# Rope on head halves held in separate tiles, rope tables built one stage earlier, and q/k/v row normalisation on ScalarE, in a fused MoE / attention / MoE block

## The chip, the cores and the metric

One core of a Trainium2 chip runs the whole kernel. The metric is device time in microseconds (us) of one execution; lower is better. Three runs of the kernel before gave 2362.2 us as median (2358.91 to 2364.97).

## The reference, cut to what matters

The block works on x of 2 x 2048 rows of 256 numbers and applies three layers, all in float32:

```python
x = x + 0.5 * ffn(layernorm(x))      # 8 experts, top 2, capacity 1280 rows each
x = x + attn(layernorm(x))           # 16 heads of 16
x = x + 0.5 * ffn(layernorm(x))      # the same experts again
```

In the attention layer q, k and v are `x @ w_qkv + b_qkv`. The last 1369 of the 2048 rows of q and k are rotated per head (rope): with the head's 16 numbers split into a first half x1 and a second half x2 of 8 each, `x * cos + concat(-x2, x1) * sin`. The rows ahead of them stay as they are, which is the same as cos = 1 and sin = 0. Softmax over all 2048 keys, the product with v and a projection follow.

## The kernel before, in words

The kernel is one straight program in six stages, each a block with a barrier at its end, so that no engine enters a stage before all have left the one ahead: `route(0)`, `experts(0)`, `qkv`, `attention`, `route(1)`, `experts(1)`. Each engine's order is written out by hand. Engines meet through semaphores; a queue never overtakes itself, so what stands behind a waiting instruction on an engine waits too.

**Routing** (`route`, L398) takes chunks of 512 rows. VectorE (DVE) normalises and picks two experts per row, and GpSimd (POOL) issues 16 indirect DMAs per chunk, L577, that scatter the rows into expert slots. Its block ends when the last scatter has landed.

**Experts** (`experts`, L726) runs eight experts; the rows come back through indirect DMAs that add into the residual in DRAM (L943, POOL), and the block ends when the last of them has landed. In the first of the two calls it has side work, `prepare` (L247): it loads w_qkv and reorders its columns (L283), loads the bias, and, at the end of the stage, makes the rope tables `cosT` and `sinT`: DVE spreads the cos and sin rows over the heads (L298), TensorE (PE) transposes (L307), ScalarE (ACT) copies out of PSUM (L314), in eight groups of 512 columns. SP loads the weights of experts 0 and 1 for the third layer at the end of the stage too (L781).

**The q/k/v stage** (`qkv`, L974 to L1165) is what the change is mostly about. It takes the 4096 rows in eight chunks of 512 (`c`), two buffers each. For one chunk:

- SP loads the rows (L998); DVE takes mean and variance, two chunks ahead (`stats`, L1119); POOL turns the variance into 1/std (`norm_rstd`, L353: L356 adds epsilon, L358 raises to -0.5).
- DVE subtracts the mean and scales, four tiles of 128 x 256 (`norm_apply`, L360, L365), into `xn`.
- PE transposes `xn` into the PSUM tile `pT` (`norm_turn`, L369, eight transposes), and ACT copies that to `xT` (`norm_evacuate`, L377, L379).
- PE makes four projection groups f = 0 to 3 (L1039; f = 0, 1 are q, f = 2, 3 are k; in each group 8 heads, the first halves of the heads on partitions 0 to 63, the second halves on 64 to 127) into two alternating PSUM banks `pQ`, and two groups of v (L1050, here V0 and V1). Its order in a chunk is f0, f1, V0, f2, V1, the transposes of the next chunk, f3.
- DVE does the rope of each group (L1123): L1130 makes `ta` = (q + bias) * cos, 128 x 512, and L1133 twice makes `tb` = (other half + bias) * sin, 64 x 512, reading the other half's partitions. It also adds the bias of v (L1157).
- POOL adds `ta` and `tb` to `tr` (`add`, L1087); ACT rounds `tr` to the high part (`high`, L1071); POOL subtracts to get the low part (`lowest`, L1091), two items later; SP stores both parts to `qk_parts` in DRAM (L1013).

ACT's order over the items k = 0 to 3 of a chunk is set in its `body` (L1073). Ahead of `high` of item 3 it evacuates the next chunk's transposes:

```python
for k in range(ITEMS):
    n = ITEMS * i + k
    if k % FT == 3 and not (last and k >= FT):
        evacuate(2 * i + k // FT + 1, 1 - k // FT)
    high(n, k % RING, 2 * i + k // RING)
```

So the next chunk's `xT` is copied only after `high` of item 2, and that waits for POOL's sum of item 2. When all stores of chunks 0 to 5 have landed, SP issues `load_parts(0)` (L950), the loads of the first two heads, ahead of the stores of chunks 6 and 7; when these loads have landed, PE and DVE make the first 16 tiles of score maxima (L970, L1163), and the stage ends.

**Attention** (`attention`, L1168) works on 16 pairs of heads. At its start SP issues the next loads and eight small DMAs (L1244), then the rows of maxima (L1235) that the first scores (L1295) wait for. The exponentials go to four buffers `pt`.

## Time and profile before

| | |
|---|---|
| median of 3 runs | 2362.2 us (2358.91 to 2364.97) |
| the profiled execution | 2359.29 us |
| its span, first to last instruction | 2357.2 us |
| mean granted TensorE clock | 0.950 of full speed |
| busy, share of the span | PE 89%, DVE 83%, ACT 56%, POOL 23% |
| `route(0)` and `experts(0)` | 0 to 391.86 us of the span |
| `qkv` | 391.86 to 557.4 us |
| `attention` | 557.4 us to about 1945 us |
| `route(1)` and `experts(1)` | to 2357.2 us |

Every time of the profile is counted in microseconds from the first instruction of this one execution. The busy shares are means over stages with different limits, so they are read stage by stage. A line number names the source line of an instruction, or that of a helper. PE's ends are modelled, so the distance from one start to the next is the surer number there.

### The profile page before, as it was taken

The page shows a single profiled execution, that of the slowest core. Times are in us where ns is not written, and L with a number is a line of the kernel's source. Part 1 is how long each engine was busy: PE and PEld are TensorE (multiplying, and loading weights), DVE is VectorE, ACT ScalarE, POOL GpSimd, SP SyncE. Part 2 cuts the span into 40 slices and gives each one's busy share as a digit, 9 for nine tenths or more (in the row PEclk, how much of TensorE's full clock was granted, in tenths as well). Part 3 has the DMA queues.
Part 4 walks back from the last instruction along what each step waited for, and adds up shares of the span by engine and source line. Part 5 has one row for each costly group of instructions (what it writes and reads, how often), then busy time and mean ns, then how long its engine had stood idle before and what let it go on. Part 6 is the DMA issues. An engine that isn't in the chain of part 4 may idle for free. (4 is left out here: it accounts for less than half of the span.)

```text
span 2357.2 us, 41886 instructions
## 1 busy us (share of the span) xinstructions
PE 2089.3 (89%) x16849; PEld 1170.8 (50%) x16849; DVE 1963.9 (83%) x3742; ACT 1319.9 (56%) x1445; POOL 549.1 (23%) x596
## 2 busy tenths in 40 slices
PE   4379997777999999999999999999999995639998
PEld 3369995443333333333333333333333334539998
DVE  5557775988899999999999999999999925747775
ACT  2223332210577777777777777777777781223332
POOL 5745553662000000000000000000000002645554
PEclk9999997985799999999999999999999997769999
DMA  7624455232000100000000010000001013524443
GB/s 251 220 65 121 121 127 154 107 134 99 2 30 13 38 32 9 36 33 20 23 33 29 14 37 33 8 36 33 21 23 35 13 42 110 174 71 101 114 112 61
DMA packets 99299, 161.01 MB, mean 68 GB/s; under 512 B 15524, under 2 KB 70116, under 8 KB 95972
## 3 DMA queue, kind: packets, MB, share of 16 engines
q1 hardware_dynamic: 78980, 124.35, 15.6%
q0 software_dynamic: 17664, 27.41, 6.0%
q10 hardware_dynamic: 2464, 6.60, 0.7%
q8 instruction: 133, 2.18, 0.4%
q14 instruction: 58, 0.48, 0.1%
HBM read 94.15 MB, written 67.85 MB: 69 GB/s over the span
## 5 line engine op out<-in xcount | busy, mean ns | idle before, releaser
L1376 DVE TENSOR_REDUCE mx<-pM 128x1 f32<-128x512 f32 x2032 | 1274.8, 684 | 37.9 <-PE pM L970 37.2
L1363 ACT ACTIVATE pt<-pS 128x1024 f32<-128x1024 f32 x1024 | 1049.3, 1025 | 323.7 <-PE pS L1295 317.0
L1311 PE MATMUL pOv<-pt,vh 128*32 128x256 f32 x8192 | 656.7, 392 | 15.8 <-ACT oe L1353 12.9
L970 PE MATMUL pM<-hk,hq 48*128 48x512 f32 x2032 | 589.6, 509 | 11.9 <-DVE mx L1376 3.4
L970 PEld LDWEIGHTS pM<-hk,hq 48*128 48x128 f32 x2032 | 237.5, 187 | 462.0 <-DVE mx L1376 440.4
L1295 PE MATMUL pS<-hq,hk 50*128 50x512 f32 x2048 | 459.3, 403 | 0.0
L1311 PEld LDWEIGHTS pOv<-pt,vh 128*32 128x32 f32 x8192 | 162.4, 108 | 390.7 <-issue 209.8
L1431 POOL CAST mp<-mx 128x16 fp32r<-128x16 f32 x32 | 6.3, 196 | 1289.9 <-DVE mx L1384 1289.9
L854 ACT ACTIVATE hfe<-pHe,b1ce 128x640 f32<-128x640 f32 x128 | 101.9, 796 | 266.4 <-issue 194.1
L1295 PEld LDWEIGHTS pS<-hq,hk 50*128 50x128 f32 x2048 | 223.9, 188 | 16.9 <-issue 16.5
L577 POOL DMA_INDIRECT slots<-rowsr,destr x128 | 127.4, 996 | 50.1 <-issue 37.3
L379 ACT ACTIVATE xTr<-pTr 128x1024 f32<-128x1024 f32 x16 | 16.4, 1024 | 152.8 <-PE pTr L374 152.8
L897 DVE TENSOR_TENSOR ybe<-pOe,B 128x256 f32<-128x256 f32 x80 | 33.8, 422 | 79.7 <-PE pOe L818 79.7
L818 PE MATMUL pOe<-W2se0hi,hide0hi 128*128 128x256 f32 x320 | 91.9, 287 | 0.5 <-DVE hide0lo L889 0.5
L818 PE MATMUL pOe<-W2se1hi,hide1hi 128*128 128x256 f32 x320 | 91.9, 287 | 0.4 <-DVE hide1lo L889 0.4
L818 PE MATMUL pOe<-W2se0hi,hide0lo 128*128 128x256 f32 x320 | 90.5, 283 | 0.0
L818 PE MATMUL pOe<-W2se1hi,hide1lo 128*128 128x256 f32 x320 | 90.5, 283 | 0.0
L818 PE MATMUL pOe<-W2se0lo,hide0hi 128*128 128x256 f32 x320 | 90.5, 283 | 0.0
L818 PE MATMUL pOe<-W2se1lo,hide1hi 128*128 128x256 f32 x320 | 90.5, 283 | 0.0
L1039 PE MATMUL pQ<-xTq,wqk 128*128 128x512 f32 x128 | 72.4, 707 | 19.9 <-ACT xTq L379 19.9
L943 POOL DMA_INDIRECT resid<-Ye,XEe x40 | 71.7, 1792 | 66.2 <-issue 45.5
L943 POOL DMA_INDIRECT out<-Ye,XEe x40 | 71.6, 1789 | 66.4 <-issue 45.0
(159 smaller groups left out, 2705.1 us busy)
## 6 DMA issues: line engine op xcount, KB each, us to landing
W<-L_ffn_w SPq DMA_DIRECT2D x32, 1024.0 KB, 8.0
qk_parts<-spl SPq DMA_DIRECT2D x32, 512.0 KB, 2.8
XEe<-slots SPq DMA_DIRECT2D x16, 645.0 KB, 4.3
hq<-qk_parts SPq DMA_DIRECT2D x32, 256.0 KB
hk<-qk_parts SPq DMA_DIRECT2D x32, 256.0 KB
attn<-oe SPq DMA_DIRECT2D x64, 128.0 KB
slots<-empty ACTq DMA_DIRECT2D x8, 645.0 KB, 10.8
XR<-L_attn_x SPq DMA_DIRECT2D x8, 512.0 KB, 5.3
```

The costliest lines, as they stand in the source:

```text
L379: nc.scalar.activation(nb.xT[q][:], nb.pT[:], ACT.Copy).then_inc(nb.xT_ready, 1)
L577: nc.gpsimd.indirect_dma_start(out=slots, out_offset=bass.IndirectOffsetOnAxis(ap=dest[q][:, k, j:j + 1], axis=0), in_=rows[q][:, k, j, :] ...
L818: ins = nc.tensor.matmul(pO[:, (SLOT_TILES * q + j) % 2, 0:D], hid[b][:, f, j * P:(j + 1) * P], W2s[a][:, f, :], start=(f == 0 and n == 0) ...
L854: nc.scalar.activation(hf[f % HRING][:].rearrange("p (h c) -> p h c", h=2), pH[:, f % 2, :, 0:HH], ACT.Gelu, bias=b1c[q][:, f:f + 1]).then ...
L897: nc.vector.tensor_tensor(out=y[:], in0=pO[:, (SLOT_TILES * q + j) % 2, 0:D], in1=B2[q][:], op=ALU.add).then_inc(o_out, 1)
L943: nc.gpsimd.indirect_dma_start(out=resid[m], out_offset=bass.IndirectOffsetOnAxis(ap=XE[q][:].bitcast(I32)[:, j, D + 1:D + 2], axis=0), in ...
L970: return nc.tensor.matmul(bank, q[r:r + QROWS, t * P:(t + 1) * P], k[r:r + QROWS, j * CHUNK:(j + 1) * CHUNK], start=True, stop=True)
L1039: ins = nc.tensor.matmul(pQ[:, f % 2, :], wqk[:, k, f * P:(f + 1) * P], nb.xT[q][:, k, :], start=(k == 0), stop=(k == KD - 1))
L1295: ins = nc.tensor.matmul(pS[:, g, e, :], hk[r // 2][SIDE * e:SIDE * e + MROWS, u * P:(u + 1) * P], hq[r // 2][SIDE * e:SIDE * e + MROWS, c ...
L1311: ins = nc.tensor.matmul(pO[32 * j:32 * (j + 1), cols], vh[r // 2][:, u, e, :], pt[u % RING][:, g, e, cols], start=(u == 0 and part == 0), ...
L1363: nc.scalar.activation(pt[u % RING][:, g], pS[:, g], ACT.Exp, scale=DH ** -0.5).then_inc(exped, 1)
L1376: nc.vector.tensor_reduce(out=mx4[q][:, s:s + 1], in_=pM[:, bank[s], :], axis=AX.X, op=ALU.max).then_inc(m_reduced, 1)
```

## The change

The tile of a projection group now holds one half of all 16 heads: f = 0 the first halves of q, f = 1 the second halves, f = 2 and 3 the same of k. `pQ` has four banks, one for each group, and DVE does the rope of a pair of groups in four operations of 128 x 512, none of which crosses partitions; a pair is begun when both of its groups are made. The tables become four, in one tile `big` (cos of either half, -sin, sin), made at the end of `route(0)` in 16 groups. The normalisation of the rows moves from DVE to ACT (`shift_apply`), with POOL making -mean/std as well (`shift_rstd`, four small operations where there were two). `big` later serves as attention's `pt`, and two of the ring's four `spl` buffers lie in the second weight buffer, whose load moves from the end of `experts(0)` to the start of attention. SP's loops in `qkv` are written out. The cut diff:

```diff
+            def vector(dve):
+                dve.wait_ge(tab_loaded, 64)
+                for g in range(GROUPS):
+                    n, s, sign = SOURCES[g // 4]
+                    t0 = 4 * (g % 4)
+                    if g >= 2:
+                        dve.wait_ge(wide_turned, g - 1)
+                    src = tab[:, n, t0:t0 + 4, s * HALF:(s + 1) * HALF].unsqueeze(2).to_broadcast([P, 4, H, HALF])
+                    dst = wide[:, g % 2].rearrange("p t (h d) -> p t h d", h=H)
+                    nc.vector.tensor_scalar(dst, src, sign, None, ALU.mult).then_inc(wide_made, 1)
...
+        def shift_rstd(pool, nb, c, q):
+
+            hold(pool, nb.stats, c + 1, passed[1])
+            nc.gpsimd.tensor_scalar(nb.nm[q][:], nb.mv[q][:, :, 0], -1.0, None, ALU.mult)
+            nc.gpsimd.tensor_scalar(nb.ve[q][:], nb.mv[q][:, :, 1], EPS, None, ALU.add).then_inc(nb.ve_made, 1)
+            pool.wait_ge(nb.ve_made, c + 1)
+            nc.gpsimd.tensor_tensor(out=nb.rs[q][:], in0=nb.ve[q][:], in1=mhalf[:], op=ALU.pow).then_inc(nb.rs_made, 1)
+            pool.wait_ge(nb.rs_made, c + 1)
+            nc.gpsimd.tensor_tensor(out=nb.nm[q][:], in0=nb.nm[q][:], in1=nb.rs[q][:], op=ALU.mult).then_inc(nb.rstd, 1)
+
+        def shift_apply(act, nb, c, q):
+            wait(act, nb.turned, c - 1)
+            act.wait_ge(nb.rstd, c + 1)
+            for j in range(CT):
+                ins = nc.scalar.activation(nb.xn[q][:, j, :], nb.x[:, c * CT + j, :], ACT.Identity,
+                                           bias=nb.nm[q][:, j:j + 1], scale=nb.rs[q][:, j:j + 1])
             ins.then_inc(nb.normed, 1)
...
+                    if not project:
+                        tables.vector(dve)
...
-                        for q in range(2):
-                            sp.wait_ge(o_out, SLOT_TILES * (NE - 1 + q))
-                            load_weights(sp, q, q)
+                        sp.wait_ge(o_out, SLOT_TILES * (NE - 1))
+                        load_weights(sp, 0, 0)
...
-                spl = [sb(scope, f"spl{r}", [P, PARTS, CHUNK], F32R) for r in range(RING)]
-                pQ = ps(scope, "pQ", [P, 2, CHUNK])
+                spl = [sb(scope, f"spl{r}", [P, PARTS, CHUNK], F32R)[:] for r in range(2)]
+                spl += [W1[1][:, r].rearrange("p (a t) -> p a t", a=PARTS).bitcast(F32R) for r in range(2)]
+                pQ = ps(scope, "pQ", [P, FT, CHUNK])
...
                             for f in range(FT):
                                 if f == 3 and not (last and q):
                                     turn(c + 1, 1 - q)
-                                wait(pe, q_read, FT * c + f - 1)
+                                if f % 2 == 0:
+                                    wait(pe, q_read, FT * (c - 1) + f + 2)
                                 for k in range(KD):
-                                    ins = nc.tensor.matmul(pQ[:, f % 2, :], wqk[:, k, f * P:(f + 1) * P], nb.xT[q][:, k, :],
+                                    ins = nc.tensor.matmul(pQ[:, f, :], wqk[:, k, f * P:(f + 1) * P], nb.xT[q][:, k, :],
                                                            start=(k == 0), stop=(k == KD - 1))
                                 ins.then_inc(q_made, 1)
...
+                            if k % FT == 1 and not (last and k >= FT):
+                                shift_apply(act, nb, 2 * i + k // FT + 1, 1 - k // FT)
                             if k % FT == 3 and not (last and k >= FT):
                                 evacuate(2 * i + k // FT + 1, 1 - k // FT)
                             high(n, k % RING, 2 * i + k // RING)
-                    pair_loop(act, None, lambda: evacuate(0, 0), body, NCH // 2)
+                    def head():
+                        shift_apply(act, nb, 0, 0)
+                        evacuate(0, 0)
+                    pair_loop(act, None, head, body, NCH // 2)
...
-                                norm_rstd(pool, nb, 2 * i + k // FT + 1, 1 - k // FT)
+                                shift_rstd(pool, nb, 2 * i + k // FT + 1, 1 - k // FT)
...
-                        dve.wait_ge(q_made, n + 1)
-                        wait(dve, summed, n - 1)
-                        cs = cosT[:, bass.ds(qc * CHUNK, CHUNK)]
-                        sn = sinT[:, bass.ds(qc * CHUNK, CHUNK)]
-                        nc.vector.scalar_tensor_tensor(out=ta[k % 2][:], in0=pQ[:, f % 2, :], scalar=bqk[:, f:f + 1], in1=cs,
-                                                       op0=ALU.add, op1=ALU.mult)
-                        for a, b in ((0, 64), (64, 0)):
-                            ins = nc.vector.scalar_tensor_tensor(out=tb[k % 2][a:a + 64, :], in0=pQ[b:b + 64, f % 2, :],
-                                                                 scalar=bqk[b:b + 64, f:f + 1], in1=sn[b:b + 64, :],
-                                                                 op0=ALU.add, op1=ALU.mult)
-                        ins.then_inc(q_read, 1)
+                        p = (k // 2) % 2
+                        dve.wait_ge(q_made, n + 2)
+                        wait(dve, summed, n - 2)
+                        at = slice(qc * CHUNK, (qc + 1) * CHUNK)
+                        for s in range(2):
+                            own, other = f + s, f + 1 - s
+                            nc.vector.scalar_tensor_tensor(out=ta[p][:, s], in0=pQ[:, own, :], scalar=bqk[:, own:own + 1],
+                                                           in1=big[:, s, at], op0=ALU.add, op1=ALU.mult)
+                            nc.vector.scalar_tensor_tensor(out=tb[p][:, s], in0=pQ[:, other, :], scalar=bqk[:, other:other + 1],
+                                                           in1=big[:, 2 + s, at], op0=ALU.add, op1=ALU.mult).then_inc(q_read, 1)
 
                     def head():
                         stats(0, 0, 0)
                         stats(1, 1, 0)
-                        norm_apply(dve, nb, 0, 0)
 
                     def body(i, last):
                         for k in range(ITEMS):
                             n = ITEMS * i + k
                             q, f = divmod(k, FT)
                             c = 2 * i + q
-                            more = not (last and q)
                             if f == 3 and not last:
                                 stats(c + 2, q, i + 1)
-                            rope(n, k, 2 * (i % 2) + q)
-                            if f == 1 and more:
-                                norm_apply(dve, nb, c + 1, 1 - q)
+                            if f % 2 == 0:
+                                rope(n, k, 2 * (i % 2) + q)
...
                             load_parts(sp, 1, hq[1], hk[1], hd_loaded[1])
+                            load_weights(sp, 1, 1)
```

## Rows read from the trace of the kernel before

**Rows 1.** Windows by stretch; columns: length, busy (instructions) per engine, PE clock, DMA share, GB/s

```profile
391.86:557.40 165.54, 117.34 (x336) 63.53 (x336) 130.29 (x224) 27.58 (x41) 93.92 (x83) 0.82 0.38 137
...
90.00:119.00 29.00, 6.18 (x34) 5.48 (x34) 10.53 (x71) 5.16 (x5) 22.08 (x23) 1.00 0.34 118
```

**Rows 2.** Windows of single chunks of the q/k/v stage, same columns

```profile
420.90:437.54 16.64, 13.10 (x40) 6.95 (x41) 16.00 (x27) 3.43 (x5) 11.32 (x10) 0.90 0.34 126
...
505.43:522.51 17.08, 13.07 (x41) 7.29 (x41) 15.11 (x21) 3.43 (x5) 11.30 (x10) 0.90 0.36 131
```

**Rows 3.** DVE's groups, 404.11 to 522.51 (seven chunks); busy us, mean ns

```profile
L1133 DVE SCALAR_TENSOR_TENSOR tb<-pQ,bqk,sinT 64x512 f32<-64x512 f32 x56 | 42.0, 750 | 0.8
L365 DVE TENSOR_SCALAR xnq<-XR,mvq,rsq 128x256 f32<-128x256 f32 x28 | 24.0, 918 | 0.2
```

**Rows 4.** PE's timeline, chunks 0, 1, 6, 7: start, length, what [idle before]

```profile
404.11 6.25 PE L1039 MATMUL pQ<-xTq,wqk 128*128 128x512 f32 x8 [1.11 <-ACT xTq L379]
410.19 1.89 PE L1050 MATMUL pV<-wv,xTq 128*128 128x256 f32 x8
...
420.90 3.78 PE L1039 MATMUL pQ<-xTq,wqk 128*128 128x512 f32 x8 [2.78 <-ACT xTq L379]
...
505.43 5.08 PE L1039 MATMUL pQ<-xTq,wqk 128*128 128x512 f32 x8 [2.89 <-ACT xTq L379]
510.35 1.89 PE L1050 MATMUL pV<-wv,xTq 128*128 128x256 f32 x8
512.08 1.88 PE L1039 MATMUL pQ<-xTq,wqk 128*128 128x512 f32 x4
513.79 1.89 PE L1050 MATMUL pV<-wv,xTq 128*128 128x256 f32 x8
516.80 1.09 PE L374 MATMUL pTq<-ident,xnq 128*128 128x128 f32 x8 [1.12 <-DVE xnq L365]
517.73 1.88 PE L1039 MATMUL pQ<-xTq,wqk 128*128 128x512 f32 x4
522.51 6.78 PE L1039 MATMUL pQ<-xTq,wqk 128*128 128x512 f32 x8 [2.89 <-ACT xTq L379]
```

**Rows 5.** Timeline: from rope of one group to the next chunk's first projection

```profile
422.92 0.75 DVE L1130 SCALAR_TENSOR_TENSOR ta<-pQ,bqk,cosT 128x512 f32<-128x512 f32 x1 [0.28 <-PE pQ L1039]
...
448.94 0.73 DVE L1130 SCALAR_TENSOR_TENSOR ta<-pQ,bqk,cosT 128x512 f32<-128x512 f32 x1
...
453.12 1.01 ACT L379 ACTIVATE xTq<-pTq 128x1024 f32<-128x1024 f32 x1
...
454.18 5.11 PE L1039 MATMUL pQ<-xTq,wqk 128*128 128x512 f32 x8 [2.89 <-ACT xTq L379]
```

**Rows 6.** POOL's groups, 404.11 to 522.51

```profile
L1087 POOL TENSOR_TENSOR tr<-ta,tb 128x512 f32<-128x512 f32 x27 | 34.6, 1281 | 47.6 <-DVE tb L1133 47.0
...
L358 POOL TENSOR_TENSOR rsq<-veq,mhalf 128x4 f32<-128x4 f32 x6 | 6.2, 1038 | 0.5
L356 POOL TENSOR_SCALAR veq<-mvq 128x4 f32<-128x4 f32 x6 | 1.3, 225 | 0.0
```

**Rows 7.** ACT's groups that are nearest to the new operation, whole span

```profile
L854 ACT ACTIVATE hfe<-pHe,b1ce 128x640 f32<-128x640 f32 x128 | 101.9, 796 | 266.4 <-issue 194.1 <-PE pHe L805 70.9 <-DVE hide0lo L889 1.4
...
L859 ACT ACTIVATE W2se1hi<-W 128x256 fp32r<-128x256 f32 x64 | 26.1, 408 | 0.0
```

**Rows 8.** Timeline at the ends of experts(0), route(0) and the kernel

```profile
386.88 0.60 ACT L314 ACTIVATE sinT<-pOe 128x512 f32<-128x512 f32 x1 [0.25 <-PE pOe L307]
...
391.87 1.80 POOL L1103 MEMSET hk<- 32x2048 f32 x1 [9.77 <-POOLq L728]
...
126.59 0.31 POOL L275 MEMSET tab<- 128x256 f32 x1 [7.69 <-POOLq L400]
...
2349.74 1.55 POOL L943 DMA_INDIRECT out<-Ye,XEe  x1 [1.33 <-DVE Ye L900]
```

**Rows 9.** Timeline at the end of the q/k/v stage and the first scores

```profile
514.96 1.31 POOL L1091 TENSOR_TENSOR spl<-tr,spl 128x512 fp32r<-128x512 f32 x1
...
543.69 0.80 PE L970 MATMUL pQ<-hk,hq 48*128 48x512 f32 x2 [7.52 <-DMA hk<-qk_parts]
...
598.94 1.11 PE L1295 MATMUL pS<-hq,hk 50*128 50x512 f32 x2
```

More of the change, by code:

```diff
@@ L306, in tensor @@
                     for j in range(4):
-                        last = nc.tensor.transpose(prep.banks[g % 2][:, j * P:(j + 1) * P], wide[:, g % 2, j, :], ident[:])
+                        last = nc.tensor.transpose(bank[:, g % 2, j * P:(j + 1) * P], wide[:, g % 2, j, :], ident[:])
                     last.then_inc(wide_turned, 1)
             def scalar(act):
-                for g in range(8):
+                for g in range(GROUPS):
                     act.wait_ge(wide_turned, g + 1)
-                    dst = (cosT, sinT)[g // 4][:, (g % 4) * CHUNK:(g % 4 + 1) * CHUNK]
-                    nc.scalar.activation(dst, prep.banks[g % 2], ACT.Copy).then_inc(tab_written, 1)
@@ L315, in scalar @@
-                act.wait_ge(tab_written, 8)
-            prep.sync, prep.gpsimd, prep.vector, prep.tensor, prep.scalar = sync, gpsimd, vector, tensor, scalar
+                    dst = big[:, g // 4, (g % 4) * CHUNK:(g % 4 + 1) * CHUNK]
+                    nc.scalar.activation(dst, bank[:, g % 2, :], ACT.Copy).then_inc(tab_written, 1)
+                act.wait_ge(tab_written, GROUPS)
+            tables.sync, tables.gpsimd, tables.vector, tables.tensor, tables.scalar = sync, gpsimd, vector, tensor, scalar
@@ L457, in _ @@
                                 load(2 * i + q, q, i)
+                        tables.sync(sp)
                         quarter = N // 4
@@ L568, in _ @@
                     pair_loop(act, None, head, body, NCH // 2)
+                    if not project:
+                        tables.scalar(act)
                 @block.gpsimd
@@ L591, in head @@
                         norm_rstd(pool, nb, 1, 1)
+                        if not project:
+                            tables.gpsimd(pool)
                         pool.wait_ge(slots_ready, 16 * NE * (m + 1))
@@ L723, in _ @@
                     pair_loop(dve, steps, head, body, NCH // 2)
+                    if not project:
+                        tables.vector(dve)
         def experts(m):
@@ L751, in experts @@
                 block = scope.enter_context(nc.Block())
-                if prep:
-                    prep.banks = [pO[:, g, :] for g in range(2)]
                 GROUPS = [(0, 2), (2, 4), (4, 5)]
@@ L1001, in _ @@
                         load(q, q, 0)
-                    with sp.Fori(1, NCH // 2) as i:
+                    for i in range(1, NCH // 2):
                         for q in range(2):
@@ L1173, in attention @@
                 RING = 4
-                pt = [sb(scope, f"pt{r}", [P, 2, 2, CHUNK]) for r in range(RING)]
+                pt = [big[:, r].rearrange("p (g e t) -> p g e t", g=2, e=2) for r in range(RING)]
                 vh = [sb(scope, f"vh{q}", [P, KT, 2, 32]) for q in range(2)]
```

119 lines of the change are left out of this document (60 added, 59 removed).

## The prediction

> **What bounds the kernel now.** I read the page first: no engine is the bound of the whole span, so the stages are read one by one. The change works almost only inside the q/k/v stage, which lasts 165.5 us with DVE busy 130.3, PE 117.3 and POOL 93.9 us [rows 1]. The windows of single chunks say more: chunk 1 takes 16.64 us and keeps DVE busy for 16.00 of them, chunk 6 takes 17.08 us and keeps it busy for 15.11 [rows 2]. In the first, DVE is the bound. In the second it has 2 us to spare, and something else ends last. PE's timeline shows it: every chunk's first projection waits for `xT` from ACT, 2.78 to 2.89 us each time, and after that pause f0 and f1 take 3.78 us in chunk 1, 5.08 in chunk 6 and 6.78 in chunk 7 [rows 4]. So PE restarts at 1.2 GHz in some chunks and at 2.4 GHz in others; the granted clock of both chunk windows is 0.90 [rows 2]. `xT` is late because of ACT's order: the evacuation at 453.12 stands behind the rounding of item 2, and from DVE's start on the rope of f2 (448.94) to PE's next f0 (454.18) pass 5.24 us [rows 5]. That return path is the second bound, close behind DVE. The reader is to see two limits nearly level: taking one away is worth only the distance to the other.
>
> **The change, part by part.**
>
> *DVE.* In seven chunks the `tb` operations take 42.0 us and the normalisation 24.0 us [rows 3]. A 128 x 512 rope operation takes 0.75 us [rows 5], as long as one of 64 x 512 (0.750), so half of `tb` goes, 3.0 us a chunk, and all of the normalisation, 3.4 us a chunk. DVE falls from 15.1 to 16.0 us to about 9 us a chunk and is no bound any more.
>
> *POOL.* Eight additions and subtractions of 1.28 us, one power of 1.04 and one small operation of 0.23 [rows 6] make 11.5 us a chunk; two more small ones make 12.0. That lies beside the rest while a chunk takes over 12 us.
>
> *The return path.* The rope of the pair f2, f3 now begins when f3 is made, and PE makes f3 after the next chunk's transposes. But the evacuation of those transposes still stands behind the rounding of item 2, which waits for POOL's sum, which waits for this rope. Before, only f2 was on that path, and PE made V1, the transposes and f3 while it ran. Now PE has nothing left to do: after f3 comes the next chunk's f0, which waits for `xT`. So the chunk becomes one serial circle. PE's part at 2.4 GHz: a projection group 1.71 us (512.08 to 513.79), a v group 1.73 (510.35 to 512.08), the transposes 0.93 (516.80 to 517.73) [rows 4]; four, two and one of them are 6.84 + 3.46 + 0.93 = 11.2 us. The transposes wait for ACT's normalisation: f1 ends at 3.42 after f0's start, rope of the first half is done 0.31 + 1.5 later, then the sum 1.28, the rounding 0.63, and four operations on 128 x 256. No ACT row has two per-partition operands; the bounds are the plain copy of 128 x 256, 0.408, and the larger operation with one such operand, 0.796 [rows 7]. I take 0.46, near the copy, whose size it has; with ACT's overlap of 0.09 that is 1.57, so they end at 8.7 us, while PE is there at 8.6: a wait of 0.2 (up to 1.5 at 0.796). The way back: 0.31 from f3's end to DVE (422.92 against f0's end at 420.90 + 1.71), then the 5.24 us of before less one `tb` of 0.75, together 4.8 us [rows 4, 5]. Sum: 11.2 + 0.2 + 4.8 = 16.2 us at full clock, against 16.64 and 17.08 now.
>
> By the Trainium skill ("ScalarE: Activation LUTs", What ACT_TABLE_LOAD costs) an activation takes 186 ns + 0.833 ns an element and each per-partition operand adds 93 ns, so this one would take an estimated 0.585 us; the trace agrees for the plain copy (0.408 against 0.40) and for the one with one operand (0.796 against 0.81), and shows none with two. By that price the wait would be 0.65 us and the total 2.7 us higher, 2373.9.
>
> *PE's clock.* The pause before f0 grows from 2.89 to 4.8 us. Nothing in the trace shows a pause that long followed by a restart at full speed: after 2.78 us once, f0 and f1 ran in 3.78; after 2.89 us, they took 5.08 four times and 6.78 once [rows 4]; at the stage's start, after a longer rest, f0 and f1 took 6.08 to V0's start. The restart is now on the circle, so each slow one is paid in full: between 1.3 (5.08 - 3.78) and 3.0 us (6.78 - 3.78). I take the middle, 2.15, as the pause is longer than all of these. A chunk then takes 18.4 us.
>
> *Chunk by chunk.* Chunk 0 restarts cold: 16.2 + 6.08 - 3.42 = 18.9 us against 16.79 (404.11 to 420.90), +2.1. Chunks 1 to 5: 5 x 18.4 = 92.0 against 84.5 (420.90 to 505.43), +7.5. In chunk 6 the end of the stage is set: POOL's last subtraction for chunk 5 (ends 516.27, 10.8 us after f0) releases the store, and with it the loads, 27.4 us later the first score maxima at 543.69 [rows 9]. Afterwards that subtraction comes 2.15 + 3.73 + four rope operations (3.0, the second half's sum) + its sum and its own 1.28 each, about 12.5 us after f0: +1.7. The loads themselves, chunk 7 and the 16 maxima lie behind or beside this as before.
>
> *The stage's head.* Two POOL operations of 0.23 with their waits, and ACT's 1.57 for DVE's 1.38: +0.7. A table load for the new function is excluded by no row; it would come once, and I take none.
>
> *The end of experts(0).* The tables end at 387.48 and the next stage begins at 391.87, 9.77 us after POOL's last scatter instruction [rows 8]. So the landing of the scatters ended last, not the tables; dropping these saves nothing by itself. But the weights of expert 1 no longer load at that moment. After route(0) the same step takes 7.69 us, and from the kernel's last scatter (ends 2351.29) to the end of the span pass 5.9 [rows 8]. That bounds the gain at 2.1 to 3.9 us; I take 3.0.
>
> *The tables in route(0).* POOL issues scatters until 118.9 us and the next stage begins at 126.59, while DVE is busy for 10.5 of the 29 us before 119 [rows 1, 8]. So some 18 + 7 us are free. Each of 16 groups costs four transposes, at 1.2 GHz 1.1 us (what eight take at 2.4, 1.09 [rows 4]): 17.6 us. They are hidden by the scatters; a group would have to cost 1.5 us to show. The small bias loads in experts(0), now four for eight, wait under the first matmuls: nothing.
>
> *The moved weight load.* It stands on SP ahead of the eight small DMAs and the rows of maxima for the first scores. Those scores start at 598.94 with no wait before them [rows 9]. I take 0 and allow 0 to 3 us: it is 2 MB ahead of them in one queue.
>
> **Sum.** -3.0 + 0.7 + 2.1 + 7.5 + 1.7 = +9.0 us. The profiled execution took 2359.3 us, so 2368.3 on its count; the median of the runs is 2362.2, 2.9 higher, and the forecast for a median is 2371.2 us.
>
> **The rivals.**
>
> *The clock holds (not slower).* If PE restarts at 2.4 GHz in each chunk, a chunk takes 16.2 us: chunks 1 to 5 give -3.4 in place of +7.5, chunk 6 -0.4 in place of +1.7, the sum is -4.0 and the time 2358.2. It decides at a restart cost of 0.67 us a chunk, f0 and f1 in 4.45 us: below that the change is not slower. For it: chunk 1 after 2.78 us. Against it: every pause of 2.89 us. Chance 0.22.
>
> *POOL is the bound (clearly faster).* If `xT` of the next chunk is not tied to this chunk's rope, for instance because I misread the order on ACT or PE, POOL's 12.1 us set the pace, and the clock has no pause to fall in: 5 x 12.1 against 84.5 is -24.0, chunk 0 -2.0, chunk 6 -0.4, with the ends -28.7, 2333.5. Against it stands the written order. Chance 0.06.
>
> *It costs more.* Restarts at the last chunk's price, 3.0 us: 6 x 0.85 more, 2376.3; with a normalisation at 0.796 on ACT, up to 1.3 us a chunk more, and a late start of attention, up to 3, 2387. Chance 0.17.
>
> *The forecast*, restarts of 1.3 to 2.7 us: 0.55.
>
> **How the numbers follow.** About 0.3%, 7.1 us, is what a measurement of this kernel can tell from no change. Slower by more needs a restart cost over 1.8 us, or a dearer normalisation; that is two thirds of the forecast and all of the dearer rival, 0.34 + 0.17, and 0.03 more as the two costs taken at nothing (moved load, table load) can only add: 0.54. Faster by more: the second rival and a little, 0.08. The rest, 0.38, is no change. The range leaves out the second rival and the dearest corner: 2356 to 2382.
>
> **What would show it.** Right: chunks of about 18 us in PE's timeline; a pause before f0 of nearly 5 us, released by ACT's `xTq`, that by the rounding of item 2, that by POOL's sum, that by a rope which starts 0.3 us after f3; DVE busy near 9 of each chunk; f0 and f1 over 5 us after the pause; the q/k/v stage begun near 389 and longer by some 12 us. Wrong: f0 and f1 in 3.8 us after such pauses (first rival), or no pause and chunks of 12 us (second), or table groups after POOL's last scatter has landed.

## The result, and the profile after

The changed kernel takes 2379.5 us (median of 5 runs, 2376.2 to 2385.8), the kernel before 2361.0 (5 runs, 2358.3 to 2365.0): a ratio of 1.0083, 95% interval 1.0063 to 1.0104. It is slower by 18.5 us. The profiled spans are 2377.7 and 2357.2 us, 20.5 apart. Their parts, by the stages' marks in the two timelines:

| from, to | before | after | difference | forecast |
|---|---|---|---|---|
| start to SP's first load for q/k/v | 391.86 | 389.19 | -2.7 | -3.0 |
| to f0 of chunk 0 | 12.25 | 13.44 | +1.2 | +0.7 |
| chunk 0 | 16.79 | 19.14 | +2.3 | +2.1 |
| chunks 1 to 5 | 84.53 | 92.98 | +8.5 | +7.5 |
| f0 of chunk 6 to the first maxima | 38.26 | 40.29 | +2.0 | +1.7 |
| to the first scores | 55.25 | 57.93 | +2.7 | 0 |
| first scores to attention's last output | 1345.8 | 1353.2 | +7.4 | 0 |
| to the end | 412.5 | 411.5 | -1.0 | 0 |

The windows of the q/k/v stage and of two of its chunks (columns as in [rows 1, 2], to which they answer):

```profile
389.19:568.78 179.59, 123.16 (x336) 65.79 (x337) 77.11 (x160) 42.71 (x73) 96.61 (x99) 0.80 0.34 126
...
459.18:477.28 18.10, 13.37 (x40) 7.33 (x40) 8.33 (x19) 5.29 (x9) 11.61 (x13) 0.88 0.30 116
477.28:496.64 19.36, 14.63 (x41) 7.83 (x41) 8.34 (x19) 5.30 (x9) 11.60 (x13) 0.85 0.28 108
```

DVE fell from 15 to 16 us a chunk to 8.3, and the chunk grew from 16.9 to 18.7 us (mean of chunks 1 to 6). No engine is busy for more than 76% of it. PE's timeline, chunks 0, 1 and 5 to 7 ([rows 4]):

```profile
402.63 6.42 PE L1072 MATMUL pQ<-xTq,wqk 128*128 128x512 f32 x8 [1.11 <-ACT xTq L410]
...
421.77 5.39 PE L1072 MATMUL pQ<-xTq,wqk 128*128 128x512 f32 x8 [4.42 <-ACT xTq L410]
...
496.64 5.40 PE L1072 MATMUL pQ<-xTq,wqk 128*128 128x512 f32 x8 [4.42 <-ACT xTq L410]
...
507.51 1.09 PE L405 MATMUL pTq<-ident,xnq 128*128 128x128 f32 x8 [0.31 <-ACT xnq L396]
508.44 1.88 PE L1072 MATMUL pQ<-xTq,wqk 128*128 128x512 f32 x4
...
514.75 6.68 PE L1072 MATMUL pQ<-xTq,wqk 128*128 128x512 f32 x8 [4.42 <-ACT xTq L410]
534.15 5.40 PE L1072 MATMUL pQ<-xTq,wqk 128*128 128x512 f32 x8 [4.42 <-ACT xTq L410]
```

Each chunk has a pause of 4.42 us, where [rows 4] had 2.89 at most, and after it f0 and f1 take 5.4 us in one chunk and 6.6 to 6.7 in the next, by turns, instead of 3.78. What fills the pause is the way back, seen in the timeline of all engines from chunk 5's normalisation to chunk 6 ([rows 5]):

```profile
505.40 2.06 ACT L396 ACTIVATE xnq<-XR,nmq,rsq 128x256 f32<-128x256 f32 x4
...
510.37 0.75 DVE L1171 SCALAR_TENSOR_TENSOR ta<-pQ,bqk,big 128x512 f32<-128x512 f32 x1 [4.97 <-PE pQ L1072]
...
511.85 1.27 POOL L1126 TENSOR_TENSOR tr<-ta,tb 128x512 f32<-128x512 f32 x1 [3.33 <-DVE tb L1173]
...
513.15 0.63 ACT L1104 ACTIVATE W<-tr 128x512 fp32r<-128x512 f32 x1 [5.17 <-POOL tr L1126]
...
513.69 1.01 ACT L410 ACTIVATE xTq<-pTq 128x1024 f32<-128x1024 f32 x1
```

DVE starts when PE has made f3, POOL sums when DVE has done half of the rope, ACT rounds that sum, and only then evacuates `xTq`, for which PE waits: from 510.37 to f0 at 514.75 pass 4.4 us in which the engines work one after another and PE not at all.

SP's timeline at the stage's start and at attention's start, and PE's first maxima and scores ([rows 8, 9]):

```profile
389.19 10.81 SPq L1030 DMA_DIRECT2D XR<-resid  x6
...
581.37 19.86 SPq L172 DMA_DIRECT2D B<-L_ffn_b  x1
601.27 8.81 SPq L1280 DMA_DIRECT2D slots<-meta  x8
610.12 1.46 SPq L1270 DMA_DIRECT2D hq<-mt  x2
```
```profile
555.04 0.80 PE L999 MATMUL pQ<-hk,hq 48*128 48x512 f32 x2 [8.61 <-DMA hk<-qk_parts]
...
612.97 0.80 PE L1332 MATMUL pS<-hq,hk 50*128 50x512 f32 x2 [1.98 <-DMA hq<-mt]
```

The third transfer of the moved weight load holds SP for 19.86 us, and the row maxima go out at 610.12 us, 30.4 us after SP has issued the last load of the heads (579.70). The first scores, which [rows 9] shows without a wait, now wait 1.98 us for them. In the kernel before, SP had already been held at this place, by the eight small transfers alone:

```profile
568.57 21.31 SPq L1244 DMA_DIRECT2D slots<-meta  x8
592.87 47.23 SPq L1235 DMA_DIRECT2D hq<-mt  x3
```

There the row maxima went out 24.3 us after the last load of the heads (568.53). So the move makes them 6.1 us later, not 20.

### The profile page after: what moved, and what is told of

It is laid out like the page before. It is cut to its first block and busy times, and to the rows that moved or that the text cites. A ratio compares the mean times of both kernels' runs of the same rounds, so it can differ in the third digit from the quotient of the medians.

```text
span 2377.7 us, 41819 instructions
## 1 busy us (share of the span) xinstructions
PE 2109.0 (89%) x16881; PEld 1180.0 (50%) x16881; DVE 1913.6 (80%) x3678; ACT 1340.3 (56%) x1485; POOL 550.7 (23%) x612
## 3 DMA queue, kind: packets, MB, share of 16 engines
q1 hardware_dynamic: 78980, 124.35, 15.5%
## 5 line engine op out<-in xcount | busy, mean ns | idle before, releaser
L1413 DVE TENSOR_REDUCE mx<-pM 128x1 f32<-128x512 f32 x2032 | 1274.7, 684 | 48.1 <-PE pM L999 47.3
L1400 ACT ACTIVATE big<-pS 128x1024 f32<-128x1024 f32 x1024 | 1049.6, 1025 | 333.5 <-PE pS L1332 327.7
L1348 PE MATMUL pOv<-big,vh 128*32 128x256 f32 x8192 | 660.6, 394 | 15.8 <-ACT oe L1390 12.9
L999 PE MATMUL pM<-hk,hq 48*128 48x512 f32 x2032 | 591.8, 511 | 11.6 <-DVE mx L1413 3.5
L1348 PEld LDWEIGHTS pOv<-big,vh 128*32 128x32 f32 x8192 | 162.7, 108 | 392.6 <-issue 214.0
L1072 PE MATMUL pQ<-xTq,wqk 128*128 128x512 f32 x128 | 78.0, 755 | 32.1 <-ACT xTq L410 32.1
L1171 DVE SCALAR_TENSOR_TENSOR ta<-pQ,bqk,big 128x512 f32<-128x512 f32 x32 | 23.9, 746 | 88.6 <-PE pQ L1072 88.6
```

What stands on the lines that cost most here:

```text
L999: return nc.tensor.matmul(bank, q[r:r + QROWS, t * P:(t + 1) * P], k[r:r + QROWS, j * CHUNK:(j + 1) * CHUNK], start=True, stop=True)
L1072: ins = nc.tensor.matmul(pQ[:, f, :], wqk[:, k, f * P:(f + 1) * P], nb.xT[q][:, k, :], start=(k == 0), stop=(k == KD - 1))
L1348: ins = nc.tensor.matmul(pO[32 * j:32 * (j + 1), cols], vh[r // 2][:, u, e, :], pt[u % RING][:, g, e, cols], start=(u == 0 and part == 0), ...
L1400: nc.scalar.activation(pt[u % RING][:, g], pS[:, g], ACT.Exp, scale=DH ** -0.5).then_inc(exped, 1)
L1413: nc.vector.tensor_reduce(out=mx4[q][:, s:s + 1], in_=pM[:, bank[s], :], axis=AX.X, op=ALU.max).then_inc(m_reduced, 1)
```

## The experiments

Three questions: is the pause, and the restart after it, really what lengthens the chunk; what would the change be worth without them; and what makes attention 7.4 us longer. The medians of the kernel before on the chips used were 2363.6 (e1 to e4), 2361.8 (e5 to e8), 2365.5 (e9, e10) and 2364.0 us (e11).

### e1: xTq evacuated earlier

```diff
-                            if k % FT == 3 and not (last and k >= FT):
+                            if k % FT == 2 and not (last and k >= FT):
                                 evacuate(2 * i + k // FT + 1, 1 - k // FT)
```

> The changed kernel, with ACT's copy of the next chunk's xTq placed ahead of the rounding of item 2 instead of item 3. Theory (a circle through ACT's order, plus the clock's restart): PE no longer waits for the rope of items 2 and 3, so the 4.42 us pause ahead of f0 goes, f0 and f1 take 3.8 us in every chunk instead of 5.4 to 6.6, and POOL's 12.1 us or PE's 11.5 us set a chunk: 12.3 to 13 us instead of 18.7. Seven chunk steps save 40 to 45 us: 2335 to 2341 us. Rival (ACT's own work is what the chunk waits for: four normalisations of 2.06 us behind item 0's rounding): PE then waits 2 to 4 us ahead of the turn, the clock still falls, and a chunk stays at 16 us or more: 2360 us or above. Rival (PE's clock alone, whatever the pause): f0 and f1 stay over 5 us, about 2370 us.

Measured: 2361.1 us, ratio 1.0008 (0.9986 to 1.0029). That is the first rival; the theory's 2335 to 2341 us is missed. PE's timeline:

```profile
447.14 1.10 PE L405 MATMUL pTq<-ident,xnq 128*128 128x128 f32 x8 [3.80 <-ACT xnq L396]
448.07 7.01 PE L1072 MATMUL pQ<-xTq,wqk 128*128 128x512 f32 x12
...
463.91 1.09 PE L405 MATMUL pTq<-ident,xnq 128*128 128x128 f32 x8 [3.66 <-ACT xnq L396]
```

The pause ahead of f0 is gone and has come back ahead of the transposes, 3.8 us, behind ACT's normalisation; f3, f0 and f1 run together in 7.01 us, still partly at half clock. A chunk takes 16.7 us (429.35 to 512.82 for five). So there are two circles, one just inside the other: the second goes from the rope of f0 and f1 over POOL and the rounding of item 0 to the normalisation.

### e2: PE kept busy in the pause

```diff
                             c = 2 * i + q
+                            if not (isinstance(c, int) and c == 0):
+                                wait(pe, q_read, FT * (c - 1) + 2)
+                                for d in range(4):
+                                    nc.tensor.matmul(pQ[:, 0, :], wqk[:, 0, 0:P], nb.xT[1 - q][:, 0, :], start=True, stop=True)
                             pe.wait_ge(nb.xT_ready, c + 1)
```

> The changed kernel, with four matmuls of no use (0.94 us each, 3.8 us in all) on PE in the pause ahead of each chunk's f0, written to a bank that f0 overwrites. The output does not depend on them. Theory (the pause costs twice: its own length, and the half clock after it): the pause as such stays, filled; f0 and f1 then take 3.8 us instead of 5.4 and 6.6, a chunk takes 16.2 to 16.6 us instead of 18.7, seven chunk steps save 15 us: 2362 to 2367 us, that is the time of the kernel before within 0.3%. Rival (the restart costs nothing on the path, another engine ends the chunk anyway): 18.7 us a chunk and 2379 us, or, as the added matmuls delay f0, later still.

```profile
446.92 1.09 PE L405 MATMUL pTq<-ident,xnq 128*128 128x128 f32 x8 [0.32 <-ACT xnq L396]
449.57 3.60 PE L1068 MATMUL pQ<-xTq,wqk 128*128 128x512 f32 x8
454.17 3.70 PE L1076 MATMUL pQ<-xTq,wqk 128*128 128x512 f32 x8 [1.00 <-ACT xTq L410]
```

In this timeline L1068 is the added work, and f0 and f1 (L1076) take 3.70 us in every chunk after the first. A chunk takes 16.43 us (437.74 to 519.87 for five), and the first maxima come at 541.15, 13.9 us sooner than in the changed kernel. The mechanism is as the theory has it: a pause on the circle costs its length, and 2.3 us of slow restart on top (18.7 against 16.43 us a chunk). The time, 2368.6 us (ratio 1.0010, 0.9991 to 1.0028), lies 2 us above the theory's range. The profiled execution, one of 2375.3 us, lost its gain in attention, which had 56 us at half clock (table under e11); the other executions have no timeline.

### e3: the weights loaded later

```diff
                             load_parts(sp, 1, hq[1], hk[1], hd_loaded[1])
-                            load_weights(sp, 1, 1)
...
                             max_to_rows(x + 1, (r + 1) % CYCLE)
+                        if isinstance(x, int) and x == 0:
+                            load_weights(sp, 1, 1)
```

> The changed kernel, with expert 1's weights loaded on SP after the first two sets of row maxima of the attention instead of ahead of them. Theory: SP's issue of the third of these transfers took 19.9 us and held the eight small transfers and the row maxima behind it; without it the first scores come 2.7 us sooner after the stage's end, 2376 to 2378 us. Rival (it also slows attention, which took 7.4 us more than before between its first scores and its end): 2367 to 2371 us. Rival (the first scores wait for PE's maxima or for the clock, not for SP): 2379 us, no gain at all.

SP's and PE's timeline:

```profile
578.85 21.70 SPq L1279 DMA_DIRECT2D slots<-meta  x8
603.32 1.45 SPq L1270 DMA_DIRECT2D hq<-mt  x2
```
```profile
609.40 1.11 PE L1333 MATMUL pS<-hq,hk 50*128 50x512 f32 x2
```

The row maxima go out 6.8 us sooner, 0.9 of it because the stage ends sooner. The first scores start without a wait, 55.26 us after the first maxima (554.14 to 609.40) where the changed kernel took 57.93: 2.7 us, as the theory has it. The time is 2372.7 us, ratio 1.0045 (1.0025 to 1.0065), between the theory's range (from 2376) and the first rival's (to 2371). In the profiled execution most of what is more than 2.7 us is attention, 1348.8 us for 1353.2 with 12.5 us less at half clock; e11 shows that the changed kernel has such executions without this edit too.

### e4: the rows normalised on DVE

```diff
-                            if k % FT == 1 and not (last and k >= FT):
-                                shift_apply(act, nb, 2 * i + k // FT + 1, 1 - k // FT)
...
+                            if f == 1 and not (last and q):
+                                norm_apply(dve, nb, c + 1, 1 - q)
```

> The changed kernel, with the rows for q, k and v normalised on DVE again (1.4 us for four, behind item 1) and POOL's two further small operations gone; rope, tables and weights as in the change. Theory (ACT's normalisation costs PE only the 0.31 us wait ahead of the turn, the rest is the circle through the rope): 0.3 to 0.5 us a chunk, 2 to 4 us in all, 2375 to 2378 us; the 4.4 us pause and the 5.4 to 6.6 us of f0 and f1 stay. Rival (ACT's 2.06 us and its place behind item 0's rounding are what lengthened the chunk): 1.4 to 2 us a chunk or more, 2365 to 2370 us.

Measured: 2383.8 us, ratio 1.0079 (1.0057 to 1.0100). Theory and rival both fell: the chunk got longer, 20.4 us (439.99 to 542.23 for five). DVE's timeline at the stage's head and in a chunk, and PE's:

```profile
396.90 1.38 DVE L378 TENSOR_SCALAR xnq<-XR,mvq,rsq 128x256 f32<-128x256 f32 x4
...
469.25 4.22 DVE L378 TENSOR_SCALAR xnq<-XR,mvq,rsq 128x256 f32<-128x256 f32 x4
```
```profile
460.36 6.22 PE L1072 MATMUL pQ<-xTq,wqk 128*128 128x512 f32 x8 [4.42 <-ACT xTq L410]
...
473.54 1.09 PE L405 MATMUL pTq<-ident,xnq 128*128 128x128 f32 x8 [1.79 <-DVE xnq L378]
```

The same four operations take 1.38 us where POOL has only small ones and 4.22 us beside POOL's sums (POOL's timeline is busy from 468.10 to 473.33). The expectation took the price of the head into the loop; [rows 3] had the loop's price, 918 ns each. So the transposes wait 1.79 us for DVE where they wait 0.31 for ACT. By the Trainium skill ("GPSIMD Engine Reference", 1. Specifications) POOL's SBUF interfaces are shared with VectorE, with contention for VectorE operations that run in a two-port mode or have two SBUF inputs. The two rows agree with shared interfaces, but no run here shows in which mode these operations ran, or separates this from other causes.

So, within the change, the normalisation on ACT gains 1.7 us a chunk (18.7 against 20.4). The times alone do not show it, as the ratios 1.0083 and 1.0079 agree within their intervals; at equal half clock (table under e11) e4's profile is 8.8 us longer. The pause of 4.42 us is there with the normalisation on DVE as well, so the normalisation on ACT is not what makes it. No run has the new rope without the rest of the change.

### e5: the normalisation two chunks ahead, and e6: with weights and reciprocal moved

```diff
-                            if k % FT == 1 and not (last and k >= FT):
-                                shift_apply(act, nb, 2 * i + k // FT + 1, 1 - k // FT)
-                            if k % FT == 3 and not (last and k >= FT):
+                            if k % FT == 3 and not last:
+                                shift_apply(act, nb, 2 * i + k // FT + 2, k // FT)
+                            if k % FT == 2 and not (last and k >= FT):
                                 evacuate(2 * i + k // FT + 1, 1 - k // FT)
...
-                            if k % FT == 0 and not (last and k >= FT):
-                                shift_rstd(pool, nb, 2 * i + k // FT + 1, 1 - k // FT)
+                            if k % FT == 2 and not last:
+                                shift_rstd(pool, nb, 2 * i + k // FT + 2, k // FT)
...
-                            if f == 3 and not last:
+                            if f == 1 and not last:
                                 stats(c + 2, q, i + 1)
```

The heads of ACT and POOL also do chunk 1's normalisation.

> The changed kernel, with xTq evacuated ahead of item 2's rounding as in e1_evacuate_earlier, and everything that the normalisation needs made a chunk sooner: DVE's statistics behind the first rope, POOL's reciprocal root ahead of item 2's sum, ACT's normalisation ahead of item 3's rounding, each for the chunk after next. In e1_evacuate_earlier the pause moved from f0 to the turn, 3.8 us there, behind a normalisation at 16.8 us a chunk. Theory (two circles, one behind the other, and nothing else): both waits go, POOL's 12.1 us set the pace, 12.1 to 13 us a chunk, f0 and f1 in 3.8 us; the first scores' maxima come 38 to 44 us sooner than in the changed kernel, near 511 to 517 us in the profile, and the time is 2330 to 2342 us. Rival (a third limit lies just under the second, the stores of the parts or POOL's lag): 14.5 to 16 us a chunk, 2345 to 2358 us.

Measured: 2332.1 us, ratio 0.9881 (0.9866 to 0.9895), as the theory has it. Windows of two chunks, and PE's timeline:

```profile
439.99:451.83 11.84, 11.46 (x40) 6.82 (x40) 8.06 (x19) 5.29 (x9) 11.53 (x13) 1.00 0.46 178
463.67:475.52 11.85, 11.46 (x40) 6.83 (x40) 8.33 (x19) 5.29 (x9) 11.54 (x13) 1.00 0.47 178
```
```profile
460.54 1.04 PE L405 MATMUL pTq<-ident,xnq 128*128 128x128 f32 x8
461.41 1.88 PE L1072 MATMUL pQ<-xTq,wqk 128*128 128x512 f32 x4
463.67 3.70 PE L1072 MATMUL pQ<-xTq,wqk 128*128 128x512 f32 x8 [0.38 <-ACT xTq L410]
...
514.56 0.79 PE L999 MATMUL pQ<-hk,hq 48*128 48x512 f32 x2 [16.60 <-DMA hk<-qk_parts]
```

A chunk takes 11.85 us with PE and POOL both busy for 97% of it, the granted clock is 1.00, and the first maxima come at 514.56, 40.5 us sooner than in the changed kernel. The change did make this room; two places in the order of ACT, POOL and DVE kept it from being used.

> e5_norm_two_ahead, with expert 1's weights loaded after the first row maxima as in e3_weights_later, and the denominators' reciprocal made on DVE after its last maxima instead of between two of them. Theory: the sum of the three, e5's time less 3 us for the weights and less the 0 to 8 us that PE runs at half clock after the reciprocal's 1.2 us pause, depending on the execution: 2325 to 2336 us. Rival (the half clock in attention comes from elsewhere): as e5 less 3 us at most, and 1.2 GHz near 1880 us of the span in its profile.

e6 adds the edits of e3 and e7. Measured: 2327.7 us, ratio 0.9861 (0.9847 to 0.9875), the fastest here, 34 us under the kernel before and inside the theory's range; its interval overlaps that of e5, so the time does not decide between theory and rival. The first scores start 2.8 us sooner than in e5 (570.05 for 572.84), and there is no half clock near the reciprocal.

### e7: the reciprocal later

DVE makes the attention's reciprocals one unit later, behind its last maxima, and SP stores them one unit later (`UNITS - 3` becomes `UNITS - 2`, `UNITS - 2` becomes `UNITS - 1`).

> The changed kernel, with the denominators' reciprocal alone moved behind DVE's last maxima, where PE does not wait for it. Theory (half of attention's added 7.4 us and of its spread from run to run is the half clock after that 1.2 us pause, which some executions have and some have not, before the change as well): no half clock near 1885 us in any profile, attention near 1346 to 1349 us from first scores to last output, median 2372 to 2376 us. Rival (the 7.4 us belong to the change, its tables or its transfers): attention stays near 1353 us, 2379 us.

What it aims at, in the changed kernel's timelines of DVE and PE, and its windows around it and at the attention's start:

```profile
1882.59 1.75 DVE L1457 RECIPROCAL den<-den 128x256 f32<-128x256 f32 x1
```
```profile
1884.94 0.49 PE L999 MATMUL pM<-hk,hq 48*128 48x512 f32 x1 [1.20 <-DVE mx L1413]
```
```profile
1886.50:1902.00 15.50, 15.50 (x88) 5.06 (x86) 9.20 (x15) 7.46 (x8) 0.00 (x0) 0.50 0.08 25
613.00:628.00 15.00, 15.00 (x80) 5.45 (x80) 8.93 (x14) 8.06 (x8) 0.00 (x0) 0.50 0.00 1
```

PE waits 1.20 us, once, and then runs at half clock for 15.5 us. Measured in e7: 2376.0 us, ratio 1.0058 (1.0046 to 1.0070). There is no fall near 1885 us, as the theory has it, and the median lies at the upper end of its range. But there are 30 us at half clock at the attention's start, and 1350.3 us from first scores to last output, which is neither the theory's 1346 to 1349 nor the rival's 1353.

Two profiles without a fall (e6, e7) would not prove that the reciprocal makes it, as five of the eleven profiles with the pause have none either. What ties the two is the place: all six falls inside the loop begin 1 to 2 us behind this pause, and none begins anywhere else in it. The half clock at the attention's start is something else; its length alone varies by 20 us and more, and no run here shows why.

### e8: the kernel before with the weights moved

> The kernel before, with only expert 1's weight load moved from the end of experts(0) to attention's start on SP, where the change has it; tables, rope and normalisation as before. Theory (the landing of the scatters among the weights' transfers ends that stage, not the tables): the q/k/v stage begins 2 to 3 us sooner, near 389 us, the chunks stay at 16.9 us, and the first scores lose up to 3 us against that: no change, 2358 to 2364 us. Rival (the tables that end at 387.5 us hold the stage's end): it begins at 391.5 us as before, and the later scores make it 2362 to 2366 us.

The edit is the change's own: expert 1's load leaves experts(0) and follows `load_parts` at the attention's start. SP's and PE's timeline:

```profile
388.30 0.94 SPq L997 DMA_DIRECT2D XR<-resid  x2
...
567.96 20.30 SPq L173 DMA_DIRECT2D B<-L_ffn_b  x1
```
```profile
600.42 0.80 PE L1295 MATMUL pS<-hq,hk 50*128 50x512 f32 x2 [3.00 <-DMA hq<-mt]
```

With the tables still in place the stage begins 3.6 us sooner than at 391.86: POOL waits 5.96 us after its last scatter (at 388.31) where [rows 8] have 9.77. It was the weights, not the tables. The first maxima come 2.2 us sooner (541.46), and the first scores 1.5 us later (598.94 before): the move gains 2.2 us up to the maxima and loses 3.7 behind them, on SP's queue. 2362.9 us, ratio 1.0007 (0.9987 to 1.0027).

### e9 and e10: the kernel before, reordered, and with PE kept busy

e9 has e5's reordering with the normalisation on DVE; e10 has three matmuls of no use ahead of f0, into pV's first bank.

> The kernel before, with the reordering of e5_norm_two_ahead alone: xTq evacuated ahead of item 2's rounding, statistics, reciprocal root and normalisation (here still on DVE) made for the chunk after next. Rope on 64-partition halves, tables and weights as before. Theory (in the kernel before the circle is the second bound, with DVE's 15.1 to 16.0 us a chunk right behind it, so that it takes the change and the reordering together to reach POOL's 12 us): 15.2 to 16 us a chunk instead of 16.9, 6 to 12 us in all, 2350 to 2356 us, DVE busy over 95% of a chunk. Rival (the reordering alone does it, the change's rope and ACT normalisation add little): 12 to 13.5 us a chunk, 2328 to 2340 us. Rival (DVE bounds the chunk before already, and the order is worth nothing): 2362 us.

> The kernel before, with three matmuls of no use (0.94 us each) in PE's pause of 2.89 us ahead of f0, as in e2_pe_kept_busy; the output does not depend on them. Theory (before, too, f0 and f1 at half clock lengthen most chunks, but DVE is next): f0 and f1 in 3.8 us, a chunk 15.5 to 16.2 us instead of 16.9, 5 to 10 us in all, 2352 to 2357 us; so at full clock the change is no gain either (16.4 us a chunk in e2_pe_kept_busy). Rival (DVE is the bound and hides the slow restarts): 16.8 us a chunk, 2360 to 2363 us.

Windows of chunks in e9, then in e10:

```profile
451.13:466.70 15.57, 11.96 (x40) 6.66 (x41) 15.18 (x27) 3.43 (x5) 10.81 (x11) 1.00 0.36 135
466.70:482.83 16.13, 13.44 (x40) 7.24 (x41) 15.41 (x27) 3.55 (x5) 11.66 (x11) 0.89 0.35 131
```
```profile
438.24:454.90 16.66, 14.35 (x47) 7.80 (x47) 16.03 (x27) 3.43 (x5) 11.33 (x10) 1.00 0.34 128
```

PE's timeline of e10:

```profile
438.24 3.79 PE L1043 MATMUL pQ<-xTq,wqk 128*128 128x512 f32 x8 [0.32 <-ACT xTq L379]
...
449.19 1.09 PE L374 MATMUL pTq<-ident,xnq 128*128 128x128 f32 x8 [1.99 <-DVE xnq L365]
```

e9 is its theory's case: DVE is busy for 96 to 97% of 15.6 to 16.1 us, the first maxima come 6.4 us sooner (537.26), 2358.1 us, ratio 0.9980 (0.9959 to 1.0001). The time is 2 us above the theory's range, and its interval touches that of no change; it is the timeline that sets the theory against the rivals. The reordering alone is worth little, the change alone less than nothing, both together 30 us. In e10 my theory fell and the rival holds: f0 and f1 take 3.8 us, but what PE wins there it loses ahead of the transposes, 1.99 us where [rows 4] have 1.12, and a chunk takes 16.7 us, 2366.6 us, ratio 1.0005 (0.9983 to 1.0027). In the kernel before, DVE hid the slow restarts.

### e11: the changed kernel once more

> The changed kernel as it is, for more executions beside the kernel before on one chip. Its profile had 19 us more at half clock in attention than that of the kernel before, which made 7.4 of the 20.5 us between the two spans; without them 13 us are left. Theory (that half clock comes and goes by execution in either kernel): single times spread over 10 us or more, the lowest at 2366 to 2371 us, the median 2370 to 2378 us, some 10 to 14 us above the median of the kernel before on the same chip. Rival (it belongs to the change): no execution under 2375 us, median 2378 to 2384 us, 16 to 20 us above.

Measured: 2377.4 us (2368.2 to 2382.5, 6 runs), 13.4 us above the kernel before on that chip, ratio 1.0062 (1.0038 to 1.0086). The profiled execution was the one of 2368.2 us. Its windows around the reciprocal and at the attention's start:

```profile
1866.00:1894.00 28.00, 26.69 (x244) 10.13 (x244) 27.84 (x48) 21.38 (x22) 1.10 (x3) 1.00 0.06 16
612.15:627.15 15.00, 15.00 (x104) 5.97 (x106) 11.11 (x18) 9.88 (x10) 0.00 (x0) 0.72 0.01 1
```

The same kernel, and attention takes 1342.9 us instead of 1353.2. For all profiles, the table gives the time at half clock between first scores and the start of attention's last output (from windows of 7 us, each with its granted clock), that stretch's length, and the span brought to 15 us of half clock. Each us is counted as 0.42 us, the slope between e11 and e2:

| profile | half clock, us | attention, us | span | span at 15 us |
|---|---|---|---|---|
| before | 15.1 | 1345.8 | 2357.2 | 2357.2 |
| after | 34.2 | 1353.2 | 2377.7 | 2369.6 |
| e11 (after) | 8.3 | 1342.9 | 2366.4 | 2369.2 |
| e1 | 15.8 | 1345.9 | 2356.3 | 2356.0 |
| e2 | 56.4 | 1363.0 | 2373.5 | 2356.1 |
| e3 | 21.7 | 1348.8 | 2368.4 | 2365.6 |
| e4 | 39.3 | 1356.1 | 2388.6 | 2378.4 |
| e5 | 8.4 | 1342.9 | 2325.7 | 2328.5 |
| e6 | 15.0 | 1344.8 | 2325.8 | 2325.8 |
| e7 | 30.0 | 1350.3 | 2375.1 | 2368.8 |
| e8 | 14.7 | 1345.6 | 2356.0 | 2356.1 |
| e9 | 47.3 | 1359.6 | 2362.7 | 2349.1 |
| e10 | 40.7 | 1356.4 | 2366.3 | 2355.5 |

The two profiles of the changed kernel, 11.3 us apart, agree within 0.4 us once this is taken out. So the theory holds for these profiles: the change costs 12 us, and the rest of the 20.5 was this execution's clock. The medians are 13.4 and 18.5 us apart in the two comparisons.

Every execution is on record with its span and its mean granted clock, and this tells more. PE's clock has two levels here, 1.2 and 2.4 GHz, so a mean of 0.94 of full speed stands for 12% of the time at half clock. In the changed kernel's executions the span rises by 0.41 us (the five of the result) and 0.43 us (the six of e11) for each us at half clock, with correlations of 0.97 and 0.98: nearly all of their spread goes with the clock. Less what the profiles have outside attention, attention had an estimated 23 to 29 us at half clock in the kernel before (means of four sets, 76 executions) and 36 and 27 us in the changed kernel (5 and 6 executions). That is too few to say whether the changed kernel draws long stretches more often; the question stays open.

## Why the prediction was right, and by how much too low

The sign, the place and the mechanism were right: slower, in the q/k/v stage, by a circle through ACT's order. The size was too low: +9.0 us forecast, 18.5 between the medians. Between the two spans it is 20.5; of the 11.5 us that this is above the forecast, 7.4 are attention and 2.7 the moved weight load, and the terms of the q/k/v stage are within 1 us each.

- *DVE* and *POOL*: right. DVE is busy for 8.3 us a chunk (forecast about 9), POOL for 11.6 (12.0).
- *The return path*: right. The circle at full clock was put at 16.2 us; e2 shows 16.43. Two small errors cancel in it: the way back was put at 4.8 us and takes 4.6, counted alike from f3's end (508.44 + 1.71) to f0 at 514.75, of which the profile shows 4.42 as the wait; and f0 and f1 were put at 3.42 us, where 3.6 pass to V0's start even at full clock (420.90 to 424.52 before).
- One row was misread: not every chunk of the kernel before waited 2.78 to 2.89 us for `xT`. Chunk 2 waited 1.55 us (437.54), and f0 and f1 then took 3.79. It changes no term of the sum, but it was a second restart at full speed for the first rival.
- The normalisation on ACT was mis-sized: 0.46 us an operation, where the trace has 0.586, and 2.06 us for four, where I took 1.57. It costs less on the path than in sum, since the transposes wait only 0.31 us (0.2 forecast). The estimate from the Trainium skill ("ScalarE: Activation LUTs", What ACT_TABLE_LOAD costs), 0.585 us, was exact; the wait of 0.65 us that I worked out from it was not.
- *PE's clock*: right, with some luck. 2.15 us a restart was the middle of two bounds, and nothing in the rows spoke for the middle; the restarts cost 1.6 and 2.8 to 2.9 us in turn, 2.2 in the mean, and in e4 the same pause costs 2.4 to 2.5. e2 shows that they are real, and the rival "The clock holds" is out: its 16.2 us a chunk needed work in the pause that the change does not have.
- *Chunk 6*: +2.0 for +1.7, but the working does not give its number. The terms named for POOL's last subtraction add up to 11.4 us, not to the 12.5 that the sum used; with 11.4 the forecast would have been about 1 us lower. The subtraction ends 13.2 us after f0 (527.92 for 514.75).
- *The stage's head*: +1.2 for +0.7, by the same ACT price.
- *The end of experts(0)*: right, -2.7 for -3.0, and for the reason given: e8 moves the weights alone and gets 3.6.
- *The tables in route(0)*: right, hidden by the scatters but for 0.4 us; the last of these comes 0.5 us later (118.46 for 117.94), and the next stage begins at 126.98 for 126.58.
- *The moved weight load*: here the sum failed. "I take 0 and allow 0 to 3 us": it costs 2.7, as e3 shows by taking it back. The rows showed that SP would issue the load ahead of the transfers that the first scores wait for, and that these scores had no wait; they did not show how much slack the scores had. The row maxima leave 6.1 us later and the scores start 2.7 us later, so the slack was some 3.4 us, an estimate. What was left out is how long an issue can hold SP; the kernel before already showed it, with 21.31 us for the eight small transfers.
- Attention's own 7.4 us was in no part of the sum. e11 shows the same kernel without it. What was missing is not a step but a width: the time of the dense loop depends on how long PE runs at half clock in it.

The reading "two limits nearly level" of the kernel before holds too: e10 takes the pauses away and gains nothing, as DVE then sets 16.7 us; e9 takes the circle away and gains 1.3 us a chunk (15.6, from 419.44 to 513.10 for six), as DVE is next.

## What to carry to other kernels

Before work is taken off a bound engine, follow the chain of waits that lies just below it around its whole circle, through the written order of each in-order engine. If it closes, move the operation that closes it in the same change; and look for the next circle inside it, as e1 shows. A pause of TensorE on such a circle is to be priced with the slow restart after it, and matmuls of no use in the pause tell the two apart.

## What the runs showed that was not expected

- A pause of 1.2 us in a dense loop was followed by 14 to 17 us at 1.2 GHz in five of the eleven profiles that have it at the reciprocal (after, e2, e4, e9, e10), by a few us in one (e1) and by none in five; without the pause (e6, e7) there was no fall there. At the attention's start PE ran at half clock for 8 to 43 us in the same code, though the windows above show it busy throughout. Each us of it cost 0.42 us, and this is most of the spread of a kernel's times, 10 to 20 us: in every set of runs the spans follow the mean granted clock, with correlations of 0.84 to 0.98.
- The pauses of 4.42 us were followed by restarts that cost 1.6 and 2.8 to 2.9 us in turn, chunk by chunk, in the changed kernel and in e3 (1.3 to 1.6 and 2.7 to 2.9 in e7), but by 2.4 to 2.5 us each time in e4 from chunk 2 on, where a chunk is 20.4 us.
- A broadcast of 128 KB, issued behind two transfers of 1 MB, held SP for 19.7 to 20.3 us (after, e5, e7, e8); without it the eight small transfers behind took 21.7 us (e3; 21.3 in the kernel before) instead of 8.8. That points to the queue ahead, not the transfer itself, as what sets the time of an issue; it was not tried apart.
- Four normalisations on DVE took 1.38 us where POOL had only operations of 128 x 4 and 4.22 beside its sums of 128 x 512; the four on ACT took 2.06 us beside such sums.
